# Attention scores of two heads from separate halves of the array's rows, in place of one contraction padded with zeros

### What does this kernel compute?

```
n   = layernorm(x)
q   = n @ Wq + bq ;  k = ctx @ Wk + bk ;  v = ctx @ Wv + bv        # 16 heads x 16 channels
att = softmax(clip(q k^T / 4, -1e4, 1e4)) v ;  x = x + tanh(g0) * (att @ Wo + bo)
h   = rmsnorm(layernorm(x)) * norm_w
x   = x + tanh(g1) * (shared MLP(h) + the top two of 8 expert MLPs(h), weighted by sigmoid scores)
```

### What does the change do?

`ROWS` falls from 112 to 48. The scores of head a contract rows 64a to 64a + 47 of both stacks alone, so head 0 uses the upper half of the array's rows and head 1 the lower. Both heads of a pair now stand in plane 0 of `q_stack`, and no row of a score matmul is zero. The memsets of `k_stack` and of plane 0, and the one of the upper half of plane 1, go; the lower half of plane 1 is cleared instead, and is the new source of zeros for the four DMAs. SyncE's wait for the zeros goes. The number, size and order of all matmuls, DMAs and exponentials, and every other semaphore, stay.

```diff
-    ROWS = 64 + len(PASSES) * DH
+    ROWS = len(PASSES) * DH
...
-                        for rows, stack, part in ((k_rows, k_stack, parts[0]), (q_rows, q_stack[:, :, a], parts[1]))]
+                        for rows, stack, part in ((k_rows, k_stack, parts[0]), (q_rows, q_stack[:, :, 0], parts[1]))]
...
-                    sp.wait_ge(zeros_set, 1)
...
-            step(nc.gpsimd.memset(k_stack[32:64, :, :].bitcast(F32), 0.0))
-            step(nc.gpsimd.memset(q_stack[0:64, :, 1, :].bitcast(F32), 0.0))
             norm_x(0)
-            step(nc.gpsimd.memset(q_stack[32:64, :, 0, :].bitcast(F32), 0.0))
-            nc.gpsimd.memset(q_stack[64:P, :, 0, :].bitcast(F32), 0.0).then_inc(zeros_set, 1)
+            nc.gpsimd.memset(q_stack[64:P, :, 1, :].bitcast(F32), 0.0).then_inc(zeros_set, 1)
...
-                               q_stack[64:P, :, 0, :].bitcast(F32)).then_inc(zeros_out, 16)
+                               q_stack[64:P, :, 1, :].bitcast(F32)).then_inc(zeros_out, 16)
...
-                return mm(dst[:, a, :], k_stack[0:ROWS, 2 * g + i, kt * P:(kt + 1) * P],
-                          q_stack[0:ROWS, 2 * g + i, a, :], start=True, stop=True)
+                rows = slice(64 * a, 64 * a + ROWS)
+                return mm(dst[:, a, :], k_stack[rows, 2 * g + i, kt * P:(kt + 1) * P],
+                          q_stack[rows, 2 * g + i, 0, :], start=True, stop=True)
```

### What did one profiled run look like?

How to read it: one execution, slowest core, us unless ns; L and a number is a source line. 1 busy time by engine, 2 the same in 40 slices (tenths; PEclk the granted TensorE clock), 3 DMA queues, 4 the chain that set the end, 5 groups by cost and what they waited for, 6 DMA issues and landing times. The chain is left out here.

```text
span 803.5 us, 14123 instructions
## 1 busy us (share of the span) xinstructions
PE 740.7 (92%) x5201; PEld 555.1 (69%) x5201; DVE 432.4 (54%) x780; ACT 562.0 (70%) x873; POOL 126.5 (16%) x164
## 2 busy tenths in 40 slices
PE   3799819999999999999998995999999999999997
PEld 2688704334444444344437995999999999999997
DVE  2987750001322232232446773787777786776767
ACT  1476518998788878888874442878778778778753
POOL 5511160000010310211030140011111101101100
PEclk9899968999999999999999997999999999999999
DMA  8289928276463918291210048467577576676345
GB/s 247 110 236 251 299 91 184 34 85 71 48 79 40 150 22 108 37 145 34 72 43 19 1 143 221 135 239 244 202 246 236 197 257 214 214 264 209 133 151 185
DMA packets 79911, 118.44 MB, mean 147 GB/s; under 512 B 10564, under 2 KB 58264, under 8 KB 79832
## 3 DMA queue, kind: packets, MB, share of 16 engines
q1 hardware_dynamic: 70064, 100.68, 48.2%
q0 software_dynamic: 4640, 13.92, 6.3%
q10 hardware_dynamic: 5128, 2.84, 1.4%
HBM read 86.67 MB, written 30.73 MB: 146 GB/s over the span
## 5 line engine op out<-in xcount | busy, mean ns | idle before, releaser
L856 ACT ACTIVATE prob<-sc 128x1024 f32<-128x1024 f32 x256 | 248.0, 1022 | 62.3 <-PE sc L1530 62.2
L1439 PE MATMUL sc<-xt_p,w_p 128*128 128x256 f32 x1392 | 181.1, 286 | 3.3 <-issue 1.8
L881 ACT ACTIVATE h_f<-sc,b_sb 128x256 f32<-128x256 f32 x232 | 99.3, 491 | 116.4 <-issue 98.1
L1439 PEld LDWEIGHTS sc<-xt_p,w_p 128*128 128x128 f32 x1392 | 170.5, 191 | 7.2 <-issue 6.4
L1530 PE MATMUL sc<-q_stack,k_stack 112*128 112x512 f32 x512 | 152.4, 420 | 7.0 <-issue 6.5
L1530 PEld LDWEIGHTS sc<-q_stack,k_stack 112*128 112x128 f32 x512 | 87.4, 190 | 82.8 <-ACT prob L856 53.7
L1557 PE MATMUL pv<-prob,v 128*17 128x512 f32 x1024 | 134.7, 598 | 0.3 <-ACT prob L856 0.3
L1327 DVE TENSOR_TENSOR h_p<-h_f,h_p 128x512 fp32r<-128x512 f32 x116 | 79.9, 690 | 68.2 <-ACT h_p L884 68.0
L884 ACT ACTIVATE h_p<-sc,b_sb 128x256 fp32r<-128x256 f32 x232 | 100.2, 503 | 0.0
L1668 PE MATMUL pv<-w_p,h_p 128*128 128x256 f32 x720 | 88.7, 283 | 0.0
L1668 PEld LDWEIGHTS pv<-w_p,h_p 128*128 128x128 f32 x720 | 87.4, 191 | 0.0
(11 more groups left out here) (240 smaller groups left out, 663.2 us busy)
## 6 DMA issues: line engine op xcount, KB each, us to landing
w_raw<-in_L_ffn_ew SPq DMA_DIRECT2D x42, 1024.0 KB, 7.2
k_stack<-k_rows SPq DMA_DIRECT2D x48, 256.0 KB, 9.6
k_rows<-stage_p SPq DMA_DIRECT2D x32, 256.0 KB, 5.7
q_stack<-q_rows SPq DMA_DIRECT2D x48, 128.0 KB, 10.3
x_in<-slot_x SPq DMA_DIRECT2D x21, 257.0 KB, 6.2
q_rows<-stage_p SPq DMA_DIRECT2D x16, 256.0 KB, 3.5
y_tok<-q_stack POOLq DMA_DIRECT2D x4, 1024.0 KB, 14.9
w_raw<-in_L_ffn_sw SPq DMA_DIRECT2D x4, 1024.0 KB, 7.8
```

The lines of the kernel that those rows point to most:

```text
L856: nc.scalar.activation(prob[w % 2][u % 2][:, :, :], sc[u % 3][:, :, :], ACT.Exp, scale=SCALE).then_inc(exp_done, 1)
L881: last = nc.scalar.activation(h_f[f % 2][:, m % 2, :], hps(f)[:, m % 2, :], ACT.Relu, bias=b1_sb[s % 3][:, m:m + 1])
L1439: last = mm(dst, lhs(a, k), rhs(b, k), start=(i == 0), stop=(i == len(todo) - 1))
```

### How long did it take before?

| what | value |
|---|---|
| median of 3 runs (lowest to highest) | 809.33 us (804.24 to 813.02) |
| the profiled execution: its time, its span | 805.26 us, 803.5 us |
| preparation, 0 to 104 us: TensorE busy | 80.54 us |
| from 104 to the first score matmul at 121.4 us: TensorE busy | 0.48 us |
| attention, 121.4 to 417.5 us: TensorE, ScalarE busy | 295.30 us, 251.34 us of 296.10 |
| MLP, 417.5 to 803.5 us: TensorE busy | 364.38 us of 386.00 |
| mean granted TensorE clock | 0.977 |

### What was expected?

TensorE was taken to bound attention, with ScalarE close behind. Terms of 20 + 10 + 1 + 4 = 35 us off the profiled 805.26 us gave 770, or 774 us for the median; range 755 to 814.

### Did it help?

New time over old: 0.9564, so faster.

The change makes the kernel faster: a median of **772.73 us** (771.32 to 774.31, 4 runs) against 807.36 us (804.24 to 813.02, 4 runs) for the kernel before, ratio 0.9564, 95% interval 0.9503 to 0.9625. The prediction was 774 us. The profiled execution took 772.28 us with a span of 770.5 us, 33.0 less than before.

What follows compares the result with a forecast made beforehand.

Steps and rivals of the forecast that it cites:

- The bound: In attention TensorE sets the pace; a turn without post step can gain 0.27 us before ScalarE becomes the bound.
- The score group: Score matmuls of a turn: both heads side by side take 0.40 us off, between 0.35 and 0.46.
- Plain turns: The 76 attention turns without a post step: 0.27 us off each, 20 us in all.
- Post turns: The 52 attention turns with a post step: 0.40 us off less 0.20 for the shape change, 10 us in all.
- Cold start: First eight score matmuls, at 1.2 GHz: 1.7 us may go, 1 us counted as the exponentials then bind.
- Memset hold: Preparation: one memset fewer holds VectorE beside the norm of batch 0; 4 us off, of a possible 0 to 6.
- MLP: The stage after attention: runs as before and only moves up, no change in its time.
- A: Rival, score matmuls: the halves run one after the other, plain turns gain nothing; 805 to 815 us, chance 0.14.
- B: Rival, score matmuls: a change of half costs what a change of shape costs; slower, 892 or 857 us, chance 0.08.
- C: Rival, attention: TensorE's clock stays down; slower, outside the forecast range, chance 0.06.

### Why was the prediction right, point by point?

**The bound.** Right. TensorE set the pace and ScalarE stood 0.27 us a turn behind; after the change ScalarE sets it. Shortening the exponentials showed it: the plain turn falls from 1.83 to 1.64.

**The score group.** Taken as 0.40 off, with 0.46 as the upper bound. It is 0.46: 1.12 to 0.66. The second head's weights do not load 0.11 behind the first's; both start within 0.01 us. TensorE's own floor of a plain turn is therefore 1.64, not 1.71. In plain turns this changes nothing, as the exponential binds either way.

**Plain turns.** Predicted 76 x 0.27 = 20 us; measured, from the starts of the value groups in both traces, 75 turns from 2.125 to 1.882 in the mean, 18.2 us. The steady turn falls by 0.28 for the predicted 0.27, from 2.11 to 1.83. Two turns hold most of what is missing: the first, still at 1.2 GHz, takes 2.99 for 1.83, and one turn of the last batch, in which ScalarE casts MLP weights, 3.72 where it took 3.24 before.

**Post turns.** Predicted 52 x (0.40 - 0.20) = 10; measured 2.563 to 2.299 in the mean, 52 x 0.264 = 13.7 us. The price of the shape change was well read from the values-to-scores rows, 0.18 against 0.20; the gain was 0.06 larger. Together, 0.46 - 0.18 = 0.28; the mean is lower, as the MLP's first transpose has no scores behind it and its turn got 0.2 longer. The price also shows alone, in the kernel with both heads in one half. The Trainium skill's rule that a change of tiling mode drains TensorE (TensorEngine Tiling (Array Packing), Tiling Modes, Key Properties) agrees with the trace for row halves too, 0.90 for 0.82 from the post step to the scores. The Trainium skill has weight loads pulled ahead of running matmuls where row groups don't conflict, or into the background buffer (TensorE: Matmul & The Clock Gate, Part 3, The mechanism). The trace agrees with the buffer: the second pair uses the rows of the first, and with its loads in the open, 0.11 more, the group would be 0.77; it is 0.66.

**Cold start.** Predicted 1; what is left of the 32.7 us after the two terms above is 0.8, all of it ahead of the first values. But the clock stayed at 0.50 for 6.5 us from the first score, not 3.4, and the first plain turn lost 1.2 by it. One pair of traces does not show that the halves caused this: with 112 rows and one memset moved, the clock stayed at 0.50 for 6.3 us.

```profile
119.05:122.47 3.42, 2.66 (x12) 1.28 (x16) 0.00 (x0) 2.21 (x3) 0.00 (x0) 0.50 0.98 211
122.47:125.88 3.41, 3.41 (x16) 0.65 (x12) 0.00 (x0) 2.52 (x4) 0.00 (x0) 0.50 0.95 199
125.88:129.30 3.42, 3.27 (x28) 0.86 (x24) 0.00 (x0) 3.23 (x5) 0.00 (x0) 1.00 0.96 205
```

**Memset hold.** Predicted 4 of 0 to 6; the trace has 2.0 at the first score. At the transposes the lead was 5.1 us (34.45 to 29.37), 1.8 of it from inputs that landed earlier in this run, so 3.3 from the memset for the 3.2 counted. The clock did not stay up for it: it fell at 30.3 and was back at 33.7. The lead shrank to 2 by 104 us, behind the stretch that DMA paces (DMA share 0.99 to 1.11 from 44 to 96 us before). Even the 2.0 is one pair of traces: the same preparation has its first score at 118.1 to 121.4 in four of them, the old one at 121.4 and, in the run of the scores alone, 123.7. The kernel before with this edit alone shows 3.2 at the first score and 0.5 to 7.2 in time.

**MLP.** Predicted unchanged; it took 1.7 longer. Its start is cold for 6.8 us (398.94 to 405.8); before, the clock fell after the last stretch of the earlier trace rows, at 435.35, and was back at 438.76. After, the stretch ahead of the fall and the first cold one:

```profile
395.53:398.94 3.41, 1.76 (x12) 1.40 (x12) 2.45 (x6) 1.05 (x3) 0.00 (x0) 1.00 0.00 0
398.94:402.36 3.42, 2.61 (x13) 2.39 (x12) 2.37 (x8) 0.00 (x0) 0.00 (x0) 0.50 0.02 5
```

The other traces bear this out. From the end of the last value group the rest took 384.2 and 384.5 us in the two traces without this cold stretch in the MLP, 384.8 to 386.0 in five with 3.4 us of it, and 386.2 to 387.0 in seven with 6.8 or a little more, one of them with scores as before the change. So the 1.7 us go with the clock and not with the scores; why the stretch is long or short stays open.

**The rivals.** A (halves in turn) and B (a drain between heads) fall with the two starts 0.01 us apart at most. C did not come about, with a mean clock of 0.99 in attention. Yet it may have been nearer than its 0.06 says: in the kernel with both heads in one half the clock stayed down for a whole batch with TensorE never idle. I had argued that a full TensorE would bring the clock back, and that run shows a full one that did not.

**The sum.** 18.2 + 13.7 + 0.8 + 2.0 - 1.7 = 33.0 against 35. The post turns gave 3.7 more than predicted, the plain turns, the cold start, the memsets and the MLP 1.8, 0.2, 2.0 and 1.7 less. That these nearly cancel, and the sum comes within 2 us, is partly luck; the mechanism of the two large terms is not.

### What carries over to other kernels?

Heads that contract few rows can share the array by row halves, and a pair then takes the time of one; count the gain only down to the turn of the next engine (here 1.84 of ScalarE against 1.64 of TensorE), and charge 0.2 us wherever a group of another shape comes right before. Behind such a gain look for the new bound: two casts taken from ScalarE, or scores ready ahead of it, shortened attention by 2 us each. The largest further gain here lay outside the stage, in GpSimd's additions beside VectorE's test. When a gain ahead of a stage paced by DMA is counted, look at how much of it is still there where that stretch ends.

### What did the runs show of the hardware?

- The clock: TensorE, busy 122.00 of 122.00 us, stayed at 1.2 GHz while each score matmul used the same 48 rows, and rose 1.6 us after whole-array matmuls had come. With both halves in use it rose 5.8 to 9.0 us after the first score in eleven traces, with 112 rows 3.4 and 6.3 in two. Which property of the work decides was not separated.
- VectorE beside GpSimd: a 16x4 operation took 2.17 us beside GpSimd's additions and 0.15 without them, and a normalization 3.68 beside a memset and 0.397 alone; a TENSOR_REDUCE beside an addition took 0.14. Moving the additions brought the first score 5.3 us forward, each of the two memsets moved alone 3.2 and 0.2, in single traces.
- Row halves: two matmuls of 48 rows each, one in either half, start within 0.01 us of each other, their weight loads too.
